# A graph-attention layer on one core: three row buffers, paired edge matmuls, and the sums of a step one period later

**Profiler page.** How to read it: one execution, slowest core, us unless ns; L and a number is a source line. 1 busy time by engine, 2 the same in 40 slices (tenths; PEclk the granted TensorE clock), 3 DMA queues, 4 the chain that set the end, 5 groups by cost and what they waited for, 6 DMA issues and landing times. The chain is left out here.

```text
span 4275.9 us, 90075 instructions
## 1 busy us (share of the span) xinstructions
PE 3598.1 (84%) x21236; PEld 3134.2 (73%) x21236; DVE 3103.3 (73%) x9417; ACT 2389.9 (56%) x5065; POOL 3089.8 (72%) x3265
## 2 busy tenths in 40 slices
PE   5788888888888888888888888888888888888868
PEld 4677777777777777777777777777777767777757
DVE  7577777767777777777777777777777777777756
ACT  5455555555555555555555555555555555555535
POOL 3777777777777777777777777777777777777746
PEclk8778777878887888888788888878888888888788
DMA  6533333333343333433433334334333343343334
GB/s 175 126 84 79 79 86 79 79 84 80 80 88 79 87 80 79 89 80 80 86 80 85 83 80 88 80 82 86 79 85 81 79 89 79 80 88 80 80 117 126
DMA packets 206196, 374.57 MB, mean 88 GB/s; under 512 B 74871, under 2 KB 140552, under 8 KB 197816
## 3 DMA queue, kind: packets, MB, share of 16 engines
q0 software_dynamic: 103136, 217.83, 24.1%
q1 hardware_dynamic: 102100, 154.28, 15.4%
q10 hardware_dynamic: 704, 0.20, 0.0%
HBM read 346.20 MB, written 25.88 MB: 87 GB/s over the span
## 5 line engine op out<-in xcount | busy, mean ns | idle before, releaser
L437 POOL DMA_INDIRECT work<-table_dram,meta x3125 | 2955.3, 946 | 1028.6 <-issue 879.2
L575 PE MATMUL ps<-work,selmem 128*128 128x133 f32 x12500 | 2177.3, 333 | 209.8 <-DVE U L897 114.5
L575 PEld LDWEIGHTS ps<-work,selmem 128*128 128x128 f32 x12500 | 1920.6, 232 | 349.1 <-DVE U L897 268.3
L897 DVE TENSOR_TENSOR U<-U,ps 128x266 f32 x3125 | 1326.4, 424 | 602.6 <-PE ps L575 507.3
L1089 ACT ACTIVATE selmem<-selmem 128x768 f32<-128x768 f32 x1125 | 895.3, 796 | 1306.2 <-PE ps L575 1272.2
L1083 ACT ACTIVATE selmem<-iota,ncrel 128x256 f32<-128x256 f32 x3125 | 1354.6, 493 | 0.0
L527 PE MATMUL ps<-we,work 64*128 64x132 f32 x6250 | 1185.4, 329 | 37.5 <-DVE work L747 26.9
L527 PEld LDWEIGHTS ps<-we,work 64*128 64x128 f32 x6250 | 941.9, 220 | 223.0 <-issue 99.9
L747 DVE TENSOR_TENSOR work<-work,ps 128x396 f32<-128x396 f32 x1125 | 589.8, 524 | 203.4 <-DMA work<-table_dram,meta 196.8
L877 DVE TENSOR_TENSOR work<-work,ps 128x384 f32<-128x384 f32 x1125 | 576.1, 512 | 0.0
L561 PE MATMUL ps<-r,hot 1*128 1x4 f32 x250 | 60.5, 310 | 166.7 <-DVE r L853 162.3
(11 more groups left out here) (114 smaller groups left out, 1939.0 us busy)
## 6 DMA issues: line engine op xcount, KB each, us to landing
work<-in_ef SPq DMA_DIRECT2D x125, 800.0 KB
work<-table_dram,meta POOLq DMA_INDIRECT x3125
seg<-in_seg SPq DMA_DIRECT2D x125, 50.8 KB
table_dram<-U SPq DMA_DIRECT2D x12, 528.0 KB, 3.9
neigh_dram<-U SPq DMA_DIRECT2D x1, 6272.0 KB, 25.1
U<-neigh_dram SPq DMA_DIRECT2D x24, 256.0 KB, 3.1
out_h<-selmem SPq DMA_DIRECT2D x24, 256.0 KB, 2.5
meta<-in_meta SPq DMA_DIRECT2D x125, 37.5 KB
```

Source lines behind the costliest of these rows:

```text
L437: pool.indirect_dma_start(G[q][:, t, 0:TW], None, table, bass.IndirectOffsetOnAxis(ap=meta_sb[q][:, t:t + 1], axis=0)).then_inc(s_gat[q][c ...
L575: mm = pe.matmul(agg_ps[t % 3][:, b * UW:(b + 1) * UW], sel[cc % 3][:, t - cc * CT, b * P:(b + 1) * P], G[pe_slot[0]][:, t, :], start=True ...
L897: dve.tensor_tensor(two, two, agg_ps[t % 3][:, 0:2 * UW], ALU.add).then_inc(s_acc, 1)
```

**Old kernel.**

| what | value |
| --- | --- |
| median of 3 runs (lowest to highest) | 4272.04 us (4257.77 to 4279.22) |
| the profiled execution: its own time, its span | 4277.65 us, 4275.9 us |
| busy, share of the span: TensorE / its weight loads / VectorE / ScalarE / GpSimd | 84% / 73% / 73% / 56% / 72% |
| granted TensorE clock, mean of the span | 0.818 |
| data moved | 374.57 MB, 88 GB/s over the span |

**Computes.**

```python
h = relu(layernorm(x))
xp = concat([h[src], edge_attr], 1) @ W.T + b            # 400000 x 128
e = sum(xp.reshape(-1, 4, 32) * attn_vec, -1)            # a score per edge and head
a = exp(e - segment_max(e, dst)[dst]); a = a / segment_sum(a, dst)[dst]
neigh = segment_sum(xp.reshape(-1, 4, 32) * a[:, :, None], dst).reshape(-1, 128)
y = relu((neigh + h) @ W_out.T + b_out)
out = x + layernorm(y) * gamma + beta
```

**Patch.** A third row buffer (`G`, with its offsets and indices) is added, so the gather of a chunk of step s waits for the sums of step s-3. The sums of step s-2 now run in period s, chunk for chunk (`LAG` 6 becomes 9); the attention of step s-1 takes one part every second chunk. The edge features of two chunks lie in the two halves of the partitions, and their matmuls alternate between row halves and PSUM banks. The weights are read from the row buffer instead of PSUM. The loop body is unrolled 6 times instead of 4.

```diff
-LAG = 6
+PAIRS = CHUNKS // 2
+EW = (TILES - PAIRS * CT) * P
+LAG = CHUNKS
-UNROLL = 4
+UNROLL = 6
...
-        G = [work[:, q * TILES * UW:(q + 1) * TILES * UW].rearrange("p (t w) -> p t w", w=UW) for q in range(2)]
-        ef_sb = [work[0:ED, 2 * TILES * UW + q * SE:2 * TILES * UW + (q + 1) * SE] for q in range(2)]
+        G = [work[:, q * TILES * UW:(q + 1) * TILES * UW].rearrange("p (t w) -> p t w", w=UW) for q in range(3)]
+        ef_sb = [work[:, 3 * TILES * UW + q * EW:3 * TILES * UW + (q + 1) * EW] for q in range(2)]
...
+                for b in range(2):
+                    sp.dma_start(ef_sb[q][b * ED:(b + 1) * ED, 0:PAIRS * CT * P].rearrange("d (g e) -> d g e", e=CT * P),
+                                 paired[:, :, b, :]).then_inc(s_ef[q], 16)
+                sp.dma_start(ef_sb[q][0:ED, PAIRS * CT * P:EW], edges[:, 2 * PAIRS * CT * P:SE]).then_inc(s_ef[q], 16)
...
-            def gathers(s, q, turn):
+            def gathers(s, r, turn):
...
-                    if not isinstance(s, int) or s >= 2:
-
-                        pool.wait_ge(s_agg, (s - 2) * TILES + chunk_tiles(c)[-1] + 1)
+                    if not isinstance(s, int) or s >= 3:
+
+                        pool.wait_ge(s_agg, (s - 3) * TILES + chunk_tiles(c)[-1] + 1)
...
+            def edge_tile(q, c, i):
+
+                b, g = c % 2, c // 2
+                rows = slice(b * ED, (b + 1) * ED)
+                cols = slice((g * CT + i) * P, (g * CT + i + 1) * P)
+                return pe.matmul(e_ps[b][:, i * TW:(i + 1) * TW], ef_sb[q][rows, cols], we[rows, :], start=True, stop=True)
+
+            def edge_pair(s, q, turn, g):
...
+                    pe.wait_ge(s_add, s * CHUNKS + 2 * g)
+                for i in range(CT):
+                    low = edge_tile(q, 2 * g, i)
+                    high = edge_tile(q, 2 * g + 1, i)
+                low.then_inc(s_e, 1)
+                high.then_inc(s_e, 1)
...
@@ (TensorE) def period
-                    if new and c + 1 < CHUNKS:
-                        edge_part(s, q, turn, c + 1)
+                    if att and c % 2 == 0:
+                        attention(s - 1, c // 2)
+                    if new and c % 2 and c // 2 + 1 < PAIRS:
+                        edge_pair(s, q, turn, c // 2 + 1)
+                    if new and c == 2 * PAIRS - 1:
+                        edge_rest(s, q)
                     if more and c + 1 == CHUNKS:
-                        edge_part(s + 1, 1 - q, turn + q, 0)
-                    if att and c in (0, 1, 2, 4, 5):
-                        attention(s - 1, {0: 0, 1: 1, 2: 2, 4: 3, 5: 4}[c])
+                        edge_pair(s + 1, 1 - q, turn + q, 0)
...
@@ (VectorE) def attention: the parts at chunks 1, 2, 3, 5, 5 move to chunks 1, 3, 5, 7, 8
-                if c == 2 and part == 0:
+                if c == 3 and part == 0:
...
@@ (VectorE) def weight
-                w = pw_ps[:, 0:GH].rearrange("p (h t) -> p t h", h=HEADS)[:, ts[0]:ts[-1] + 1, :]
+                w = G[r][:, ts[0]:ts[-1] + 1, D:TW]
...
@@ (VectorE) def period
-                    v, tiles = None, []
-                    if c < LAG and old:
-                        v, tiles = s - 2, chunk_tiles(c + CHUNKS - LAG)
-                    if c == LAG and cur:
...
-                        offs = offsets(1 - q, turn - 1 + q)
-                        rescale(s - 1, offs[0])
-                    if c >= LAG and cur:
-                        v, tiles = s - 1, chunk_tiles(c - LAG)
+                    v, tiles = s - 2, chunk_tiles(c) if old else []
+                    if c == 0 and old:
...
+                        offs = offsets((r + 1) % 3, turn3 - (r < 2))
+                        rescale(v, offs[0])
```

More of the change, by code:

```diff
@@ L56, in gnn_layer @@
     FULL = N // P
-    assert 3 + UNROLL <= NS <= P and NC > GRP
+    assert 4 + UNROLL <= NS <= P and NC > GRP
     NG = -(-NC // GRP)
@@ L60, in gnn_layer @@
     NT = NS * TILES
-    TURNS = (NS - 3) // UNROLL
-    LEFT = range(2 + TURNS * UNROLL, NS)
+    TURNS = (NS - 4) // UNROLL
+    LEFT = range(3 + TURNS * UNROLL, NS)
     with ExitStack() as ctx:
@@ L85, in gnn_layer @@
         h = sb("h", [P, NC * D])
-        WK = max(2 * TILES * UW + 2 * SE, 4 * SE + 1, NC * D)
+        WK = max(3 * TILES * UW + 2 * EW, 4 * SE + 1, NC * D)
         work = sb("work", [P, WK])
-        G = [work[:, q * TILES * UW:(q + 1) * TILES * UW].rearrange("p (t w) -> p t w", w=UW) for q in range(2)]
-        ef_sb = [work[0:ED, 2 * TILES * UW + q * SE:2 * TILES * UW + (q + 1) * SE] for q in range(2)]
+        G = [work[:, q * TILES * UW:(q + 1) * TILES * UW].rearrange("p (t w) -> p t w", w=UW) for q in range(3)]
+        ef_sb = [work[:, 3 * TILES * UW + q * EW:3 * TILES * UW + (q + 1) * EW] for q in range(2)]
         ncrel_all = sb("ncrel_all", [P, TILES, NS])
-        boff = [sb(f"boff{q}", [1, TILES], I32) for q in range(2)]
-        meta_sb = [sb(f"meta{q}", [P, 3 * TILES], I32) for q in range(2)]
+        boff = [sb(f"boff{r}", [1, TILES], I32) for r in range(3)]
+        meta_sb = [sb(f"meta{r}", [P, 3 * TILES], I32) for r in range(3)]
         seg_sb = [sb(f"seg{q}", [GH, P + 2], I32) for q in range(2)]
@@ L125, in gnn_layer @@
         wx = sb("wx", [P, TW])
-        we = sb("we", [ED, TW])
+        we = sb("we", [2 * ED, TW])
         wnat = sb("wnat", [P, D + ED])
@@ L191, in gnn_layer @@
         s_u0 = sem("s_u0")
-        s_meta = [sem(f"s_meta{q}") for q in range(2)]
+        s_meta = [sem(f"s_meta{r}") for r in range(3)]
         s_seg_in = [sem(f"s_seg_in{q}") for q in range(2)]
-        s_off = [sem(f"s_off{q}") for q in range(2)]
+        s_off = [sem(f"s_off{r}") for r in range(3)]
         s_ef = [sem(f"s_ef{q}") for q in range(2)]
-        s_gat = [[sem(f"s_gat{q}_{c}") for c in range(CHUNKS)] for q in range(2)]
+        s_gat = [[sem(f"s_gat{r}_{c}") for c in range(CHUNKS)] for r in range(3)]
         s_e = sem("s_e")
@@ L260, in gnn_layer @@
         dq_cuts = [0, NS // 16 * 16, NS] if NS % 16 and NS > 16 else [0, NS]
-        WLOADS = 9
+        WLOADS = 10
         dq_v = work[:, 0:SE + 1].bitcast(I32)
@@ L312, in _, with load_meta, loads @@
             sp.dma_start(bet[:], beta.to_broadcast([P, D])).then_inc(s_wd, 16)
-            def loads(s, q):
-                peel = isinstance(s, int)
[L317 to L322, removed]
+            def load_meta(s, r):
+                if not isinstance(s, int) or s >= 3:
+                    sp.wait_ge(s_add, (s - 2) * CHUNKS)
+                    settle(sp)
+                    sp.wait_ge(s_id, (s - 2) * 2)
+                settle(sp)
+                sp.dma_start(meta_sb[r][:], meta[bass.ds(s, 1)].rearrange("o p m -> (o p) m")).then_inc(s_meta[r], 16)
+            def loads(s, q, r, more=True):
+                peel = isinstance(s, int)
+                if more:
+                    load_meta(s + 1, (r + 1) % 3)
                 if not peel or s >= 2:
@@ L349, in _ @@
             sp.wait_ge(s_segt, 1 + NBT)
-            loads(0, 0)
-            loads(1, 1)
+            loads(0, 0, 0)
+            loads(1, 1, 1)
             sp.wait_ge(s_u0, 1)
             sp.dma_start(cols_of(neigh, 0, NC), cols_in(U, 0, NC)).then_inc(s_z, 16)
+            loads(2, 0, 2)
             with nc.Fori(0, TURNS, engines=(sp.engine,), hint_back_edge=True) as k:
                 for j in range(UNROLL):
-                    loads(k * UNROLL + 2 + j, j % 2)
+                    loads(k * UNROLL + 3 + j, (j + 1) % 2, j % 3)
             for s in LEFT:
-                loads(s, s % 2)
+                loads(s, s % 2, s % 3, more=s + 1 < NS)
             sp.wait_ge(s_agg, NT)
@@ L426, in _ @@
             pool.wait_ge(s_tout, 16 * (len(t_cuts) - 1))
-            def gathers(s, q, turn):
-                pool.wait_ge(s_meta[q], (turn + 1) * 16)
+            def gathers(s, r, turn):
+                pool.wait_ge(s_meta[r], (turn + 1) * 16)
                 for c in range(CHUNKS):
-                    if not isinstance(s, int) or s >= 2:
-                        pool.wait_ge(s_agg, (s - 2) * TILES + chunk_tiles(c)[-1] + 1)
+                    if not isinstance(s, int) or s >= 3:
+                        pool.wait_ge(s_agg, (s - 3) * TILES + chunk_tiles(c)[-1] + 1)
                     settle(pool)
                     for t in chunk_tiles(c):
-                        pool.indirect_dma_start(G[q][:, t, 0:TW], None, table,
-                                                bass.IndirectOffsetOnAxis(ap=meta_sb[q][:, t:t + 1], axis=0)
-                                                ).then_inc(s_gat[q][c], 16)
+                        pool.indirect_dma_start(G[r][:, t, 0:TW], None, table,
+                                                bass.IndirectOffsetOnAxis(ap=meta_sb[r][:, t:t + 1], axis=0)
+                                                ).then_inc(s_gat[r][c], 16)
             gathers(0, 0, 0)
             gathers(1, 1, 0)
+            gathers(2, 2, 0)
             with nc.Fori(0, TURNS, engines=(pool.engine,), hint_back_edge=True) as k:
```

(180 more changed lines are left out.)

20 lines of the change are left out of this document (9 added, 11 removed).

**Predicted.** The prediction took GpSimd's gathers to bound the 125 steps. Of about 80 us to be won in the loop it took 70 back and gave 6 at the end: 64 us less, so 4,210 us, range 4,190 to 4,248 us.

**After the run.** New time over old: 1.0109, so slower.

The changed kernel takes 4319.74 us (median of 4 runs, 4308.51 to 4333.86), the kernel before 4275.63 us beside it (4 runs, 4257.77 to 4285.97). The ratio over the runs is 1.0109 with a 95% interval of 1.0062 to 1.0157 (the medians alone give 1.0103): slower by about 1%, and outside the range that was forecast. The profiled execution spans 4323.1 us, against 4275.9 before.

A forecast was written before the change was run, and what follows sets the result against it.

The forecast's parts named there:

- GpSimd paces the 125 steps: In the loop: GpSimd, not TensorE, sets the time; 3125 gathers at 1.245 us each need about 3,890 us.
- the third row buffer takes GpSimd's waits away: In the gaps between gathers: waits for TensorE's sums nearly vanish, winning back 70 of about 80 us.
- the longer lag costs about 6 us after the last gather: At the loop's end: 18 chunks instead of 15 remain after the last gather, about 6 us more.
- The change leaves the gathers as they are: In the loop's gathers: each still takes 0.944 us, so only about 80 us can be won.
- The way to the other side: In the loop: less TensorE clock, pairs waiting for adds, 32.5 us a step, about 4,330 us; slower by over 0.5%: 0.06.

**Why the prediction was wrong.**

The forecast was 4,210 us, 64 us less than before; measured were 4319.74 us, about 44 us more than the kernel before beside it. The cause is one detail of the change: VectorE's weighting of the rows (rows times weights, 1125 times) reads its weights from SBUF instead of PSUM, so that both operands lie in SBUF, and a gather of GpSimd that begins during such an instruction is held up until it ends. In the changed kernel 360 gathers began inside a weighting with over 0.17 us of it left, and 349 of them ended 0.79 to 0.84 us after it; the other 11 began within 0.04 us of its start. With the weights put back into PSUM and all else of the change kept, the kernel took 4230.41 us, 0.9876 of the kernel before (0.9832 to 0.9920), 47 us less than it and within the range that was forecast; the mean gather fell from 977 to 946 ns, and of 257 gathers that began so none was held up. With this detail alone put into the kernel before, the mean gather rose from 946 to 974 ns and the kernel took 4366.34 us, 1.0176 of it (1.0127 to 1.0224).

Point by point:

- That GpSimd paces the 125 steps, not the busier TensorE, was right. A gather of 0.944 us and a gap of 0.30 us follow each other without end; in the changed kernel TensorE's busy time fell from 3598.1 to 2979.7 us, while the stretch from the first gather to the end of the last grew by 31.9 us: the gathers' 97.0 us more, less the gaps' 65.1 us.
- That the third row buffer takes GpSimd's waits away was right. 70 us were expected, the gaps shrank by 65.1 us, and none was left that was longer than 0.32 us, where the longest before was 2.73 us.
- That the longer lag costs about 6 us after the last gather was right: it cost 7.5 us. The last stage, whose code is the same, took another 7.5 us (180.4 against 172.9), in an execution where TensorE was granted 0.80 of its clock there against 0.84; with the weights in PSUM it took 173.5 us at 0.86. Why the clock was lower there was not looked into.
- "The change leaves the gathers as they are" was the step that failed. Their instructions and count are the same, but 97.0 us were added to their own time, as VectorE's weightings now reach into them. The sum of the prediction had no term for it, and since GpSimd has no slack, all of it was paid. Counted over 0.944 us a gather, 68.4 us came from gathers that began inside a weighting. Another 31.8 us came from 57 gathers that had begun up to 0.42 us before the weighting's recorded start, while VectorE was in the instruction just ahead of it (a scan, or one of two small instructions); they too ended about 0.8 us after the weighting. The 176 gathers that began so while VectorE added sums to `U` ahead of a weighting were not held up.
- The trace of the kernel before already held the sign. VectorE's rescaling of `U` by `fac`, once a step, has both operands in SBUF, and all 8 gathers that began inside its larger instruction with over 0.17 us left were held up; of 1,348 that began so inside VectorE instructions that read PSUM, none was. One of the 8 (the rescaling ends at 3394.18 us, the gather 0.81 us later):

```profile
3393.89 0.29 DVE L868 TENSOR_TENSOR U<-U,fac 128x128 f32 x1
3393.93 1.06 POOL L437 DMA_INDIRECT work<-table_dram,meta  x1 [0.30 <-issue]
```

- The way to the other side that was named, less clock for a TensorE with less to do, did not come about. The granted clock rose, from 0.82 to 0.87 between 2000 and 3000 us. The matmul pairs did wait for the adds (827.9 us of TensorE's idle time), but on an engine that has the time. That this way was priced at about 4,330 us, near the measured time, is chance: its mechanism had no part in it.

Two other explanations were tried. The loads of the edge features come in shorter pieces in the changed kernel (274,442 DMA packets, 206,196 before); they stayed so in the run with the weights in PSUM, where the gathers were at 946 ns, so they are not the cause. And with the weights in a packed SBUF tile of their own, away from the buffer that the gathers fill, the mean gather was 975 ns and the kernel took 4327.97 us, so it is not their place in SBUF either.

The Trainium skill, on its page "SBUF — State Buffer" in the section "Who interferes with whom", says that a VectorE instruction with two SBUF inputs contends with a GpSimd instruction that reads SBUF, and one with at most one SBUF input, outside the two-port modes, does not. The traces agree for the weighting: mean gathers of 974 to 977 ns with two, 946 ns with one. The section "SBUF: two separate sides" of that page adds that whichever of the two starts first has the pair of ports that they share for its whole instruction. The traces do not bear that out for the gather: a weighting that began 0.38 us into a gather of 0.94 us took its usual 0.55 us, and the 689 full-size weightings that began 0.05 us or more into a gather took 549 ns on average, against 547 with no gather under way. Whether the gather is stopped while it reads its row numbers or somewhere else in its first tenths of a microsecond was not tried.

**What to carry to other kernels.**

Where GpSimd paces a kernel by issuing gathers, look at the operands of what VectorE does beside it: moving an operand from PSUM to SBUF can leave the instruction's own time all but unchanged (512 ns, then 518 to 520) and still cost the kernel 90 us through another engine. A prediction by the engine that sets the pace should ask of each edit, also of those on other engines, whether it can lengthen that engine's own instructions; the median will not tell (944 ns in all five kernels), the mean (946 against 974 to 977 ns) and the count of long ones (16 against 315 over 1.05 us) will. A change whose parts pull in opposite ways is worth taking apart: here all but one part was worth 1.2%.

**What the runs showed of the hardware.**

- A gather issued by GpSimd is held up when it begins while VectorE is in the weighting with both operands in SBUF: 349 of the 360 that began inside a weighting of the changed kernel with over 0.17 us of it left ended 0.79 to 0.84 us after it. With one operand of it in PSUM none of 257 was. A gather well under way is not touched: the one at 2010.84 us, 0.38 us ahead of its weighting, took 0.94 us.
- It is not the weighting alone, nor two operands alone: in the kernel before, the rescaling of `U` did it to 8 of 8, and a copy of 1x200 from SBUF to SBUF held up all 13 gathers that began inside it with over 0.17 us left. What else decides it was not tried.
- The recorded start of the VectorE instruction is not always where its effect begins: 57 gathers were caught that had begun up to 0.42 us before it, the longest of them 1785 ns against a median of 944. In all 57 the weighting came directly behind a scan of 100x128, a copy of 1x400 or a difference of 1x4, and that instruction had begun at least 0.05 us before the gather. Why these three, and not the add into `U`, is open.
- VectorE hardly paid for it: the weighting took 512 to 513 ns on average with the weights in PSUM, 518 to 520 ns with them in SBUF. The 11 in whose first 0.04 us a gather began, and was not held up, took 0.59 to 0.62 us instead of 0.55.
- TensorE was granted more clock, not less, when its work was cut: 0.818 over the span at 84% busy before, 0.864 at 69% busy after (0.862 to 0.867 in its four runs). What made it rise was not tried.
